# Another prologue, and z and the output alternating between two banks, in a pre-norm attention block on one Trainium2 core

## Chip, cores and metric

One core of a Trainium2 chip. The metric is the device time of one execution in microseconds (us); less is better. Engines: TensorE (PE in the rows; its weight loads are PEld), VectorE (DVE), ScalarE (ACT), GpSimd (POOL) and SyncE (SP), which here only issues DMAs.

## The reference

```python
# x (1, 2048, 256) fp32; 16 heads of 128
def attn(x, W_K, W_Q, W_V, W_O):
    k, q, v = (einsum('ihd,bpd->biph', W, x) for W in (W_K, W_Q, W_V))
    scores = einsum('biph,biqh->biqp', k, q)
    masked = scores * mask - 1e10 * (1 - mask)          # mask = tril(ones)
    a = softmax(masked / sqrt(128), axis=-1)
    z = einsum('biqp,biph->biqh', a, v)                  # then heads side by side
    return einsum('df,bqf->bqd', W_O, z_flat)
x = x + attn(layernorm(x), W_K, W_Q, W_V, W_O)
x = x + einsum('btd,rde->bte', layernorm(x), factors) / sqrt(8) + bias
```

## The kernel before

**Tiles.** The 2048 rows are 16 tiles of 128 rows, in four chunks of four tiles. fp32 operands are split into an f16 high part (made by ScalarE) and the f16 rest (made by VectorE, for weights and probabilities by GpSimd); each product is three f16 matmuls.

**Prologue.** Per chunk c: VectorE takes mean and variance of each tile (`tile_stats`, L740 and L742), ScalarE the root (`first_std`, L647), GpSimd four small Newton steps (`first_newton`, L312 to L319), VectorE normalises four tiles into `xn` (`normalise`, L322; the rows call it `prob`, whose memory it borrows), TensorE transposes them into the banks `z_ps` and `o_ps` (`turn_x`, L472), ScalarE copies them to `xt_hi` (L643) and VectorE the rest to `xt_lo` (L792). Beside it the weights of head 0 are scaled by their largest value: VectorE `head_amax` (L754), TensorE "max" (L441), VectorE, TensorE "spread" (L443), VectorE (L758 to L767), ScalarE scales (`w_s`, L633) and rounds (`w_hi`, L638), GpSimd makes `w_lo` (L381).

**Pieces.** A "piece" is 512 columns of K or Q (`k`, `q`, L451, six matmuls) or four tiles of V (`v`, L460, 24 matmuls) of one head; ScalarE makes its high half (L626), VectorE its low half (L787), and only then may its PSUM bank be written again. Head 0's eight K and Q pieces are made in the prologue, its V pieces after the first scores; the later heads' pieces all use the bank `m_ps`, one piece at most per slot, by the table `IN_SLOT`.

**Loop.** There are 16 slots per head, 256 in all, and 7 more. In slot k TensorE makes the scores of tile k (the tiles of a head in the order 9, 6, 8, 7, 15, 0, 14, 1, 13, 2, 12, 3, 10, 5, 11, 4; tile t has t+1 blocks of 128 columns, L572 to L578), the slot's piece, half of the values of slot k-6 (`values`, L523 to L525), the output of slot k-7 (L589 to L591) and the other half of the values. VectorE takes row maxima (L892, L894), the piece's low half, adds the output of slot k-7 to `acc` (L909) and splits z of slot k-6 (L919, L925). ScalarE makes the piece's high half, the f16 part of the probabilities of slot k-1 (`p_hi`, L694) and the exponentials of slot k (L705). GpSimd makes `p_lo` (L417), and SP issues DMA transposes of both.

**Order.** Each engine's order is written out by hand. `values(k)` starts when `z_ps` has been read (z_lo of slot k-1); `output` starts when z is split and `o_ps` has been added to `acc`. The scores of a head wait for all eight K and Q pieces of the head. After the last head come the second normalisation and the product with the summed factors, mixed into the last slots.

Of the kernel before, what the change touches and what calls it, by code (L numbers as in the profile page):

```python
# [27 lines left out]
def preln_attention_ffn(nc, x, weights, factors, bias, out):  # L28
# [23 lines left out]
    PIECES = [("max", 0, 0), ("spread", 0, 0), ("k", 0, 0), ("q", 0, 0), ("max", 1, 0), ("k", 0, 1), ("spread", 1, 0)]  # L52
    PIECES += [(w, 0, c) for w, c in HEAD_PIECES if (w, 0, c) not in PIECES]
    HEAD0 = len(PIECES)
    V_FIRST = PIECES.index(("v", 0, 0))
    SLOT_PIECE = {}
# [3 lines left out]
    assert set(IN_SLOT.values()) == set(HEAD_PIECES) | {("max", 0), ("spread", 0)}  # L60
    for k in range((H - 1) * QT):
        if k % QT in IN_SLOT:
            w, c = IN_SLOT[k % QT]
            h = k // QT + (2 if w in ("max", "spread") else 1)
            if h < H:
                SLOT_PIECE[k] = len(PIECES)
                PIECES.append((w, h, c))
    AMAX_SLOT, SPLIT_SLOT, LOAD_SLOT = 2, 12, 12
# [58 lines left out]
    def after(what, h, c):  # L127
        return PIECES.index((what, h, c)) + 1

# [25 lines left out]
    with ExitStack() as ctx:  # L155
# [54 lines left out]
        rstd = sb("rstd", [P, QT], F32)  # L210
        f_raw = sb("f_raw", [P, R, KD, D], F32)
# [12 lines left out]
        x_ps = [z_ps, o_ps]  # L224
# [6 lines left out]

        def bank_of(i):

            what, h, c = PIECES[i]
            if i >= HEAD0 or what in ("max", "spread"):
                return "m"
            return "mzom"[c] if what == "v" else (2 * c + (what == "q")) % 4
# [27 lines left out]
        xn_ready = sem("xn_ready")  # L265
# [55 lines left out]
        def normalise(engine, xn, i, t):  # L321
            engine.tensor_scalar(out=xn[:, t, :], in0=acc[:, t, :], scalar1=mean_var[:, i, 0:1], scalar2=rstd[:, i:i + 1],  # L322
                                 op0=ALU.subtract, op1=ALU.mult).then_inc(xn_ready, 1)

        @block.sync
        def _(sp):
# [15 lines left out]
            def slot(k):  # L342
# [23 lines left out]
        def _(pool):  # L366
# [61 lines left out]
        def _(pe):  # L428
            mm = nc.tensor.matmul

            def piece(i):
# [12 lines left out]
                elif what in "kq":  # L444
                    if (what, c) == ("k", 0):
                        pe.wait_ge(w_hi_done, h + 1)
                        pe.wait_ge(w_lo_done, h + 1)
# [6 lines left out]
                else:  # L454
                    for b in range(TPC):
# [9 lines left out]
            def turn_x(c):  # L465
                pe.wait_ge(xn_ready, (c + 1) * TPC)
                for kd in range(KD):
                    if c > 0:
                        pe.wait_ge(xt_hi_done, KD * (c - 1) + kd + 1)
                        pe.wait_ge(xt_lo_done, KD * (c - 1) + kd + 1)  # L470
                    for t in range(TPC):
                        last = nc.tensor.transpose(x_ps[kd][:, t * P:(t + 1) * P],  # L472
# [11 lines left out]
            for r in range(WARM_UP):  # L484
                nc.tensor.transpose(s_ps[:, 3, 0:P], ident32[:, :], ident32[:, :])
# [18 lines left out]
            def head0_values():  # L504
                for i in range(V_FIRST, HEAD0):
                    piece(i)

            def values(k, part):
# [4 lines left out]
                if part == 0:  # L513
# [5 lines left out]
                    if exists(k - 1):  # L519
                        pe.wait_ge(z_hi_ready, tiles(k - 1))  # L520
                        pe.wait_ge(z_lo_ready, tiles(k - 1))
                for b in (range(0, n // 2), range(n // 2, n))[part]:
                    mm(z_ps[:, 0:P], v_hi[:, hp, b, :], pt_hi[:, pt, b0 + b, :], start=(b == 0), stop=False)  # L523
                    mm(z_ps[:, 0:P], v_hi[:, hp, b, :], pt_lo[:, pt, b0 + b, :], start=False, stop=False)  # L524
                    last = mm(z_ps[:, 0:P], v_lo[:, hp, b, :], pt_hi[:, pt, b0 + b, :], start=False, stop=(b == n - 1))  # L525
# [3 lines left out]
            def turn_rows(i):  # L529
                pe.wait_ge(xn_ready, QT + i + 1)  # L530
# [22 lines left out]
            def scores(k):  # L553
# [436 lines left out]
```

## Time and profile before

| | |
|---|---|
| median of 3 runs | 1164.23 us (1162.98 to 1164.34) |
| the profiled execution: own time | 1165.97 us |
| its span, first to last instruction | 1164.2 us |
| busy: PE, DVE, ACT, POOL | 1119.2, 910.4, 765.1, 631.2 us |
| mean granted clock of TensorE | 0.985 of full |

A granted clock of 1.00 is 2.4 GHz, 0.50 is 1.2 GHz. Rows of a timeline give the start and the length of an instruction (or of several alike in a row) and, in brackets, how long its engine was idle before it and which instruction ended that.

### The profile page before, as it was taken

How to read it: one execution, taken by the hardware profiler on the slowest of the kernel's cores; microseconds unless marked ns; L12 is line 12 of the kernel's file. 1: busy time of each engine (PE TensorE's matmuls, PEld its weight loads, DVE VectorE, ACT ScalarE, POOL GpSimd, SP SyncE). 2: the span in 40 equal slices, each digit the busy share in tenths (PEclk: the TensorE clock that was granted, in tenths of full speed). 3: DMA queues.
4: the chain of work that ended last, by engine and by line, in shares of the span. 5: the costliest groups of instructions: out<-in, count | busy, mean ns of one | idle time of the engine just before them, and what ended most of it. 6: DMA issues, size and time to landing. Idle time of an engine off the chain costs nothing.

```text
span 1164.2 us, 30315 instructions
## 1 busy us (share of the span) xinstructions
PE 1119.2 (96%) x11976; PEld 829.2 (71%) x11976; DVE 910.4 (78%) x2504; ACT 765.1 (66%) x1084; POOL 631.2 (54%) x323
## 2 busy tenths in 40 slices
PE   5689999999999999999999999999999999999887
PEld 3447677777777777677777767777776867777676
DVE  7577878778787877878787887878787787778885
ACT  3467676676767667676766767676667767666752
POOL 2155765556565546555554646565565646456552
PEclk7999999999999999999999999999999999999998
DMA  5158778687887978888787788879678877779861
GB/s 185 42 106 151 134 127 156 132 151 137 140 151 131 152 137 147 139 146 139 133 157 130 149 141 150 139 121 169 123 153 132 153 137 134 138 131 146 153 127 59
DMA packets 582507, 159.42 MB, mean 137 GB/s; under 512 B 574048, under 2 KB 580320, under 8 KB 582368
## 3 DMA queue, kind: packets, MB, share of 16 engines
q1 hardware_dynamic: 582368, 157.49, 75.4%
q8 instruction: 97, 1.59, 0.5%
q14 instruction: 42, 0.34, 0.1%
HBM read 12.71 MB, written 2.10 MB: 13 GB/s over the span
## 4 chain that ended last, share of the span: by engine, by line
PE 90%; DVE 6%; ACT 2%; issue 1%; DMA 0%; POOL 0%; DVEq 0%; ACTq 0%
PE m_ps L451 13%; PE z_ps L523 10%; PE z_ps L525 10%; PE z_ps L524 10%; PE s_ps L572 10%; PE s_ps L574 10%; PE s_ps L573 10%; PE m_ps L460 7%; PE o_ps L589 2%; PE o_ps L591 2%; PE o_ps L590 2%; PE s_ps L578 1%; PE s_ps L451 1%; DVE neg_max L894 1%; DVE neg_max_half L892 1%
## 5 line engine op out<-in xcount | busy, mean ns | idle before, releaser
L417 POOL TENSOR_TENSOR p_lo<-prob,p_hi 128x1280 f16<-128x1280 f32 (+15 forms) x256 | 573.0, 2253 | 476.2 <-ACT p_hi L694 476.2
L523 PE MATMUL z_ps<-pt_hi,v_hi 128*128 128x128 f16 x2176 | 391.7, 220 | 7.7 <-DVE z_lo L925 6.4
L524 PE MATMUL z_ps<-pt_lo,v_hi 128*128 128x128 f16 x2176 | 391.8, 220 | 0.0
L525 PE MATMUL z_ps<-pt_hi,v_lo 128*128 128x128 f16 x2176 | 391.7, 220 | 0.0
L705 ACT ACTIVATE prob<-s_ps,exp_bias,c_score 128x1280 f32<-128x1280 f32 (+15 forms) x256 | 322.6, 1260 | 87.1 <-DVE exp_bias L900 87.1
L694 ACT CAST p_hi<-prob 128x1280 f16<-128x1280 f32 (+15 forms) x256 | 279.6, 1092 | 1.9
L523 PEld LDWEIGHTS z_ps<-pt_hi,v_hi 128*128 128x128 f16 x2176 | 214.7, 99 | 31.3 <-issue 13.1
L524 PEld LDWEIGHTS z_ps<-pt_lo,v_hi 128*128 128x128 f16 x2176 | 213.4, 98 | 16.9
L572 PE MATMUL s_ps<-k_hi,q_hi 128*128 128x512 f16 (+3 forms) x640 | 222.4, 348 | 2.8 <-DVE q_lo L787 1.5
L573 PE MATMUL s_ps<-k_lo,q_hi 128*128 128x512 f16 (+3 forms) x640 | 222.4, 347 | 0.0
L574 PE MATMUL s_ps<-k_hi,q_lo 128*128 128x512 f16 (+3 forms) x640 | 219.9, 347 | 0.0
L525 PEld LDWEIGHTS z_ps<-pt_hi,v_lo 128*128 128x128 f16 x2176 | 213.5, 98 | 0.0
L894 DVE TENSOR_REDUCE neg_max<-s_ps 128x1 f32<-128x640 f32 (+7 forms) x256 | 192.3, 751 | 16.6 <-PE s_ps L578 12.7
L892 DVE TENSOR_REDUCE neg_max_half<-s_ps 128x1 f32<-128x1024 f32 x128 | 156.2, 1221 | 23.2 <-PE s_ps L574 21.6
L909 DVE SCALAR_TENSOR_TENSOR acc<-o_ps,out_scale,acc 128x256 f32<-128x256 f32 x256 | 121.6, 475 | 6.2 <-PE o_ps L591 5.9
L919 DVE TENSOR_SCALAR z_hi<-z_ps 128x128 f16<-128x128 f32 x256 | 72.7, 284 | 47.3 <-PE z_ps L525 45.2
L626 ACT ACTIVATE k_hi<-m_ps 128x512 f16<-128x512 f32 x60 | 35.8, 597 | 105.7 <-PE m_ps L451 105.7
L574 PEld LDWEIGHTS s_ps<-k_hi,q_lo 128*128 128x128 f16 x640 | 62.7, 98 | 57.9 <-issue 0.3
L572 PEld LDWEIGHTS s_ps<-k_hi,q_hi 128*128 128x128 f16 x640 | 62.7, 98 | 50.6 <-ACT prob L705 2.4
L573 PEld LDWEIGHTS s_ps<-k_lo,q_hi 128*128 128x128 f16 x640 | 62.7, 98 | 45.6 <-issue 0.6
L626 ACT ACTIVATE v_hi<-m_ps 128x512 f16<-128x512 f32 x62 | 37.0, 597 | 79.3 <-PE m_ps L460 79.3
L787 DVE SCALAR_TENSOR_TENSOR q_lo<-m_ps,q_hi 128x512 f16<-128x512 f32 x60 | 41.5, 692 | 53.3 <-ACT q_hi L626 53.3
(125 smaller groups left out, 1738.8 us busy)
## 6 DMA issues: line engine op xcount, KB each, us to landing
w_raw<-in_weights SPq DMA_DIRECT2D x16, 512.0 KB, 4.7
pt_hi<-p_hi SPq DMA_TRANSPOSE x256, 3.7
pt_lo<-p_lo SPq DMA_TRANSPOSE x256, 3.5
acc<-in_L_attn_x SPq DMA_DIRECT2D x4, 512.0 KB, 6.1
f_raw<-in_L_ffn_factors SPq DMA_DIRECT2D x1, 2048.0 KB, 9.1
out_x<-f_raw SPq DMA_DIRECT2D x16, 128.0 KB, 1.7
bias_row<-in_L_ffn_bias SPq DMA_DIRECT2D x1, 128.0 KB, 9.1
```

What stands on the lines that cost most here:

```text
L417: nc.gpsimd.tensor_tensor(out=p_lo[:, p_place(k), columns(k)], in0=prob[:, p_place(k), columns(k)], in1=p_hi[:, p_place(k), columns(k)], o ...
L451: last = mm(to, w_part(wt, h, "qk".index(what))[:, kd, :], xt[:, kd, c * BANK:(c + 1) * BANK], start=(n == 0), stop=(n == 3 * KD - 1))
L523: mm(z_ps[:, 0:P], v_hi[:, hp, b, :], pt_hi[:, pt, b0 + b, :], start=(b == 0), stop=False)
L524: mm(z_ps[:, 0:P], v_hi[:, hp, b, :], pt_lo[:, pt, b0 + b, :], start=False, stop=False)
L525: last = mm(z_ps[:, 0:P], v_lo[:, hp, b, :], pt_hi[:, pt, b0 + b, :], start=False, stop=(b == n - 1))
L572: mm(s_ps[:, b0 + b, 0:w], q_hi[:, hp, tq], k_hi[:, hp, ks], start=True, stop=False)
L573: mm(s_ps[:, b0 + b, 0:w], q_hi[:, hp, tq], k_lo[:, hp, ks], start=False, stop=False)
L574: last = mm(s_ps[:, b0 + b, 0:w], q_lo[:, hp, tq], k_hi[:, hp, ks], start=False, stop=(b < nb - 1))
L694: nc.scalar.copy(p_hi[:, p_place(k), columns(k)], prob[:, p_place(k), columns(k)]).then_inc(p_hi_ready, 1)
L705: nc.scalar.activation(prob[:, p_place(k), columns(k)], s_ps[:, :, :].rearrange("p b n -> p (b n)")[:, b0 * BANK:b0 * BANK + w], ACT.Exp, ...
L892: v.tensor_reduce(neg_max_half[:, pp:pp + 1], s_flat[:, 0:split], AX.X, ALU.max, negate=True)
L894: v.tensor_reduce(neg_max[:, pp:pp + 1], s_flat[:, split:w], AX.X, ALU.max, negate=True).then_inc(max_done, 1)
```

## The change

Six edits. ScalarE normalises the rows of the prologue as rstd x - mean x rstd, for which GpSimd makes two more small products per chunk. The scores of a tile wait only for the K and Q pieces that this tile reads; head 0's pieces k3, q3, q0 and its four V pieces go into slots 1 to 5, and head 1's pieces into slots 6 to 15, 18 and 19 (`RAMP`). The statistics, the spread and the chunks' transposes stand in another order, with filler transposes (`keep_warm`). The pieces and the second chunk of the prologue use other banks. `w_lo` is made in two halves. In the loop z and the output of one slot lie in one bank, and consecutive slots alternate between two banks; `values(k)` waits for the addition of slot k-2.

```diff
+    PIECES = [("max", 0, 0), ("spread", 0, 0), ("k", 0, 0), ("max", 1, 0), ("k", 0, 1), ("spread", 1, 0), ("k", 0, 2), ("q", 0, 2), ("q", 0, 1)]
+    RAMP = {1: [("k", 0, 3)], 2: [("q", 0, 3)], 3: [("q", 0, 0)], 4: [("v", 0, 0)], 5: [("v", 0, 1), ("v", 0, 2), ("v", 0, 3)],
+            6: [("k", 1, 0)], 7: [("q", 1, 0)], 8: [("k", 1, 1)], 9: [("q", 1, 1)], 10: [("k", 1, 2), ("max", 2, 0)], 11: [("q", 1, 2)],
+            12: [("k", 1, 3), ("spread", 2, 0)], 13: [("q", 1, 3)], 14: [("v", 1, 0)], 15: [("v", 1, 1)], 18: [("v", 1, 2)], 19: [("v", 1, 3)]}
...
+    def needed(k):
+        h = head_of(k)
+        return max(after(w, h, c) for i in range(h * QT, k + 1) for c in range(tile_of(i) // TPC + 1) for w in "kq"
+                   if w == "k" or c == tile_of(i) // TPC)
...
+        zo_ps = [z_ps[:, :], o_ps[:, :]]
+        x_ps = [zo_ps, [s_ps[:, 3, :], s_ps[:, 4, :]], zo_ps, zo_ps]
+        def z_bank(k):
+            return zo_ps[par(k)][:, 0:P]
+        def o_bank(k):
+            return zo_ps[par(k)][:, P:P + D]
...
+        RAMP_BANK = {("k", 0): 0, ("k", 1): 1, ("k", 2): 2, ("q", 2): 3, ("q", 1): 4, ("q", 3): "z", ("q", 0): "o",
+                     ("v", 1): "z", ("v", 2): "o"}
@@ GpSimd, weights_lo
+                for a, b in ((0, 2), (2, 4)):
+                    nc.gpsimd.tensor_tensor(out=w_lo[:, h % W_BUFS, a:b, :], in0=w_s[:, a:b, :], in1=w_hi[:, h % W_BUFS, a:b, :],
+                                            op=ALU.subtract).then_inc(w_lo_done, 1)
@@ GpSimd, first_newton
+                nc.gpsimd.tensor_tensor(out=mean_rstd[:, a:b], in0=rstd[:, a:b], in1=mean_var[:, a:b, 0], op=ALU.mult).then_inc(mean_step, 1)
+                pool.wait_ge(mean_step, 2 * c + 1)
+                nc.gpsimd.tensor_scalar(out=neg_mean_rstd[:, a:b], in0=mean_rstd[:, a:b], scalar1=-1.0, scalar2=None,
+                                        op0=ALU.mult).then_inc(mean_step, 1)
@@ TensorE, prologue
+            keep_warm(WARM_UP)
             head0("max", 0, 0)
+            keep_warm(2)
             head0("spread", 0, 0)
             turn_x(0)
+            keep_warm(16)
+            turn_x(1)
             head0("k", 0, 0)
-            turn_x(1)
-            head0("q", 0, 0)
             head0("max", 1, 0)
+            turn_x(2)
             head0("k", 0, 1)
             head0("spread", 1, 0)
-            turn_x(2)
+            head0("k", 0, 2)
+            head0("q", 0, 2)
             head0("q", 0, 1)
-            head0("k", 0, 2)
-            turn_x(3)
-            head0("q", 0, 2)
-            head0("k", 0, 3)
-            head0("q", 0, 3)
+            turn_x(NC - 1)
@@ TensorE, values and output
-                    if exists(k - 1):
-                        pe.wait_ge(z_hi_ready, tiles(k - 1))
-                        pe.wait_ge(z_lo_ready, tiles(k - 1))
+                    if exists(k - 2):
+                        pe.wait_ge(acc_added, tiles(k - 2))
...
-                if exists(ko - 1):
-                    pe.wait_ge(acc_added, tiles(ko - 1))
@@ ScalarE, prologue
+            def act_normalise(c):
+                act.wait_ge(mean_step, 2 * (c + 1))
+                for t in range(c * TPC, (c + 1) * TPC):
+                    nc.scalar.activation(xn[:, t, :], acc[:, t, :], ACT.Identity, bias=neg_mean_rstd[:, t:t + 1],
+                                         scale=rstd[:, t:t + 1]).then_inc(xn_ready[c], 1)
             first_std(0)
+            act_normalise(0)
+            weights_scaled(0)
             first_std(1)
             weights_hi(0)
             xt_hi_part(0)
+            act_normalise(1)
             first_std(2)
+            xt_hi_part(1)
+            act_normalise(2)
             head0_hi("k", 0)
+            xt_hi_part(2)
+            first_std(3)
             head0_hi("k", 1)
+            head0_hi("k", 2)
+            head0_hi("q", 2)
+            act_normalise(3)
             head0_hi("q", 1)
+            xt_hi_part(NC - 1)
@@ VectorE, prologue from the fifth tile on
             tile_stats(4)
+            head0_lo("max", 0, 0)
             tile_stats(5)
             tile_stats(6)
+            head0_lo("spread", 0, 0)
             tile_stats(7)
...
+            xt_lo_part(0)
+            chunk_rstd(2)
+            tile_stats(12)
+            xt_lo_part(1)
             head_amax(1)
@@ VectorE, slot
                 row_max(k)
+                if k in AMAX_AT:
+                    head_amax(AMAX_AT[k])
                 if k == 0:
+                    xt_lo_part(NC - 1)
+                for i in SLOT_PIECES.get(k - 1 if k < LAG_PV else k, ()):
+                    piece_lo(i)
```

In slots 0 to 5 ScalarE makes the exponentials of the slot ahead of its pieces and VectorE takes the pieces' low halves one slot later; from slot 6 on both stand as before. The weights of head 1 are scaled in slot 3, of head 2 in slot 13.

## Rows read from the trace of the kernel before

**Rows 1.** The page's first part: busy time, share of the span, instructions.
```profile
PE 1119.2 (96%) x11976; PEld 829.2 (71%) x11976; DVE 910.4 (78%) x2504; ACT 765.1 (66%) x1084; POOL 631.2 (54%) x323
```

**Rows 2.** Five stretches: length, busy PE, PEld, DVE, ACT, POOL, granted clock, DMA.
```profile
0.00:43.80 43.80, 24.89 (x110) 15.35 (x111) 30.58 (x86) 17.21 (x32) 9.15 (x30) 0.81 0.41 135
43.80:78.50 34.70, 27.52 (x221) 16.00 (x222) 21.31 (x44) 20.08 (x29) 12.25 (x5) 0.95 0.42 79
78.50:130.00 51.50, 51.41 (x585) 38.94 (x583) 39.92 (x114) 35.94 (x52) 30.01 (x16) 1.00 0.79 141
130.00:1080.00 950.00, 946.82 (x10430) 704.20 (x10428) 754.68 (x2073) 650.85 (x910) 541.49 (x246) 1.00 0.81 141
1080.00:1164.20 84.20, 68.56 (x638) 54.66 (x635) 63.94 (x191) 41.03 (x64) 38.34 (x28) 0.92 0.54 109
```

**Rows 3.** Stretches between changes of TensorE's granted clock, same columns.
```profile
8.90:22.70 13.80, 6.32 (x24) 4.21 (x24) 12.21 (x37) 4.92 (x11) 2.91 (x5) 0.51 0.66 214
22.70:32.90 10.20, 6.67 (x37) 3.41 (x36) 8.66 (x28) 4.07 (x8) 1.26 (x7) 1.00 0.01 4
32.90:36.90 4.00, 3.58 (x15) 2.15 (x14) 2.58 (x6) 2.48 (x6) 0.32 (x2) 0.58 0.01 4
```

**Rows 4.** Timeline of TensorE, prologue and first slots.
```profile
13.22 1.12 PE L472 MATMUL z_ps<-ident,prob 128*128 128x128 f32 x4 [2.48 <-DVE prob L322]
...
19.00 1.01 PE L451 MATMUL s_ps<-xt_hi,w_hi 128*128 128x512 f16 x2 [3.81 <-DVE xt_lo L792]
...
43.82 0.38 PE L572 MATMUL s_ps<-k_hi,q_hi 128*128 128x512 f16 x1 [1.51 <-DVE q_lo L787]
...
54.53 0.59 PE L451 MATMUL m_ps<-xt_hi,w_hi 128*128 128x512 f16 x2 [1.46 <-ACT v_hi L626]
54.96 0.59 PE L451 MATMUL m_ps<-xt_lo,w_hi 128*128 128x512 f16 x2
...
70.11 0.80 PE L451 MATMUL m_ps<-xt_hi,w_hi 128*128 128x512 f16 x2 [2.23 <-DVE top_diag L776]
...
78.54 0.27 PE L572 MATMUL s_ps<-k_hi,q_hi 128*128 128x256 f16 x1
```

**Rows 5.** Timeline of VectorE, prologue.
```profile
5.16 0.39 DVE L740 BATCH_NORM_STATS2 stats<-acc 128x6 f32<-128x256 f32 x1
...
11.81 1.35 DVE L322 TENSOR_SCALAR prob<-acc,mean_var,rstd 128x256 f32<-128x256 f32 x4
...
14.40 3.30 DVE L322 TENSOR_SCALAR prob<-acc,mean_var,rstd 128x256 f32<-128x256 f32 x4
17.62 0.68 DVE L792 TENSOR_TENSOR xt_lo<-z_ps,xt_hi 128x512 f16<-128x512 f32 x1
...
20.09 1.21 DVE L754 TENSOR_REDUCE amax<-w_raw 128x4 f32<-128x1024 f32 x1
```

**Rows 6.** Timeline of ScalarE, prologue and first slots.
```profile
11.93 1.71 ACT L633 ACTIVATE w_s<-w_raw,w_scale 128x256 f32<-128x256 f32 x4 [0.31 <-DVE w_scale L767]
...
21.75 0.60 ACT L626 ACTIVATE k_hi<-s_ps 128x512 f16<-128x512 f32 x1 [1.33 <-PE s_ps L451]
...
47.40 1.42 ACT L705 ACTIVATE prob<-s_ps,exp_bias,c_score 128x1280 f32<-128x1280 f32 x1 [3.15 <-DVE exp_bias L900]
...
48.94 1.26 ACT L694 CAST p_hi<-prob 128x1280 f16<-128x1280 f32 x1
...
82.60 0.57 ACT L705 ACTIVATE prob<-s_ps,exp_bias,c_score 128x256 f32<-128x256 f32 x1
```

**Rows 7.** Timeline of GpSimd, prologue.
```profile
8.12 0.19 POOL L316 TENSOR_SCALAR nr<-nr_var 128x4 f32<-128x4 f32 x1
8.40 0.20 POOL L319 TENSOR_TENSOR rstd<-nr,rstd 128x4 f32<-128x4 f32 x1
...
14.79 2.12 POOL L381 TENSOR_TENSOR w_lo<-w_s,w_hi 128x1024 f16<-128x1024 f32 x1 [0.42 <-ACT w_hi L638]
```

**Rows 8.** TensorE's waits from 1080 us on: total us, times, longest us.
```profile
PE z_ps L523 <- DVE z_lo L925: 5.8, 6, 2.5
```

More of the change, by code:

```diff
@@ L60, in preln_attention_ffn, with amax_slot, split_slot, load_slot @@
     assert set(IN_SLOT.values()) == set(HEAD_PIECES) | {("max", 0), ("spread", 0)}
+    SLOT_PIECES = {}
     for k in range((H - 1) * QT):
-        if k % QT in IN_SLOT:
+        own = list(RAMP.get(k, []))
+        if k >= QT and k % QT in IN_SLOT:
             w, c = IN_SLOT[k % QT]
[L64 to L68, printed above, removed]
+            own.append((w, k // QT + (2 if w in ("max", "spread") else 1), c))
+        own = [p for p in own if p[1] < H]
+        SLOT_PIECES[k] = range(len(PIECES), len(PIECES) + len(own))
+        PIECES += own
+    assert len(set(PIECES)) == len(PIECES) == H * (len(HEAD_PIECES) + 2)
+    def amax_slot(h):
+        return {2: 9}.get(h, (h - 2) * QT + 2)
+    def split_slot(h):
+        return {1: 3, 2: 13}.get(h, (h - 2) * QT + 12)
+    def load_slot(h):
+        return split_slot(h - 1) + 1
+    AMAX_AT, SPLIT_AT, LOAD_AT = ({f(h): h for h in range(a, H)} for f, a in ((amax_slot, 2), (split_slot, 1), (load_slot, 2)))
     W_BUFS = 3
@@ L230, in wo_part @@
             return buffer[:, h % W_BUFS, 3, :]
+        RAMP_BANK = {("k", 0): 0, ("k", 1): 1, ("k", 2): 2, ("q", 2): 3, ("q", 1): 4, ("q", 3): "z", ("q", 0): "o",
+                     ("v", 1): "z", ("v", 2): "o"}
         def bank_of(i):
             what, h, c = PIECES[i]
-            if i >= HEAD0 or what in ("max", "spread"):
-                return "m"
-            return "mzom"[c] if what == "v" else (2 * c + (what == "q")) % 4
+            return RAMP_BANK.get((what, c), "m") if h == 0 else "m"
         def bank(i):
@@ L264, in preln_attention_ffn @@
         newton_step = sem("newton_step")
-        xn_ready = sem("xn_ready")
+        mean_step = sem("mean_step")
+        xn_ready = [sem(f"xn_ready{c}") for c in range(NC)]
+        xn2_ready = sem("xn2_ready")
         xt_full = sem("xt_full")
@@ L454, in piece @@
                 else:
+                    if c == 0:
+                        pe.wait_ge(w_lo_done, 2 * h + 2)
                     for b in range(TPC):
@@ L465, in turn_x @@
             def turn_x(c):
[L466 removed]
+                pe.wait_ge(xn_ready[c], TPC)
                 for kd in range(KD):
[L468 to L470 removed]
+                    before = {2: 0, 3: 2}.get(c)
+                    if before is not None:
+                        pe.wait_ge(xt_hi_done, KD * before + kd + 1)
+                        pe.wait_ge(xt_lo_done, KD * before + kd + 1)
                     for t in range(TPC):
[L472 removed]
+                        last = nc.tensor.transpose(x_ps[c][kd][:, t * P:(t + 1) * P],
                                                    xn[:, c * TPC + t, kd * P:(kd + 1) * P], ident32[:, :])
@@ L585, in output @@
                 pe.wait_ge(z_lo_ready, tiles(ko))
-                if exists(ko - 1):
-                    pe.wait_ge(acc_added, tiles(ko - 1))
                 zp, h = par(ko), head_of(ko)
-                mm(o_ps[:, 0:D], z_hi[:, zp, :], wo_part(w_hi, h), start=True, stop=False)
-                mm(o_ps[:, 0:D], z_hi[:, zp, :], wo_part(w_lo, h), start=False, stop=False)
-                mm(o_ps[:, 0:D], z_lo[:, zp, :], wo_part(w_hi, h), start=False, stop=True).then_inc(out_full, 1)
+                mm(o_bank(ko), z_hi[:, zp, :], wo_part(w_hi, h), start=True, stop=False)
+                mm(o_bank(ko), z_hi[:, zp, :], wo_part(w_lo, h), start=False, stop=False)
+                mm(o_bank(ko), z_lo[:, zp, :], wo_part(w_hi, h), start=False, stop=True).then_inc(out_full, 1)
             def slot(k):
                 scores(k)
-                if k == 0:
-                    head0_values()
-                if k in SLOT_PIECE:
-                    piece(SLOT_PIECE[k])
+                for i in SLOT_PIECES.get(k, ()):
+                    if PIECES[i] == ("k", 0, NC - 1):
+                        pe.wait_ge(xt_hi_done, KD * NC)
+                        pe.wait_ge(xt_lo_done, KD * NC)
+                    piece(i)
                 values(k - LAG_PV, 0)
```

143 lines of the change are left out of this document (51 added, 92 removed).

## The prediction, made before the change was run

> **What bounds the kernel now.** I read the page's first part before anything else: TensorE is busy for 96% of the span and no other engine for more than 78% [rows 1]. Then I cut the span into stretches [rows 2]. From 78.5 to 1080 us TensorE stands idle for 3.3 us of 1001.5: this part is bound by TensorE's own work, and whatever TensorE has done ahead of it comes off the end. Up to the first scores at 43.8 us it is busy for 24.9 us, and part of that at half its clock: the granted clock is 0.51 from 8.9 to 22.7 us and 0.58 from 32.9 to 36.9 [rows 3]. From 43.8 to 78.5 it is idle for another 7.2 us. After 1080 it is idle for 15.6 us; there VectorE is as busy as TensorE (63.9 against 68.6 of 84.2 us). So there are two places to win: the first 78.5 us, and a little of the last 84. The timeline of TensorE [rows 4] gives the marks that I compare: chunk 0 is transposed at 13.22, the first K piece starts at 19.00, the first scores at 43.82, and slot 7 (tile 1, 256 columns) at 78.54.
>
> I follow the changed order by hand to the start of slot 7, with durations from the rows, and compare there, correcting for pieces not yet made.
>
> **Unit prices.** A K or Q piece: two products of 512 columns follow each other by 0.43 us (54.53 to 54.96 [rows 4]), so six take 1.3 us, and scores take 0.22 us per 512 columns and part. Its high half takes 0.6 us [rows 6], its low half 0.7 us (the nearest row is xt_lo, 0.68, also 512 columns out of PSUM [rows 5]). Exponentials: 0.57 us for 256 columns and 1.42 for 1280 [rows 6], so 0.83 us more per 1000 columns: 2.06 for 2048. p_hi: 1.26 for 1280 [rows 6].
>
> **ScalarE's normalisation.** The trace before has no Identity with scale and bias from tiles. Bounds per chunk of four: 1.71 us (four copies with a scale, w_s) and 2.28 us (four times 0.57, exponentials of the same width, scale and bias) [rows 6]. The four w_s overlap by some 0.1 us each, so I take four at 0.48: 1.9 us. VectorE's four cost 1.35 alone, but 3.30 in chunk 1 [rows 5], which lies over GpSimd's w_lo [rows 7]. GpSimd's two products per chunk cost 0.28 us each, the distance of its Newton steps [rows 7].
>
> **Chunks 0 and 1.** Newton ends at 8.6 [rows 7], the products at 9.2, ScalarE's normalisation at 11.1, where VectorE's ended at 13.16: transposing begins 2.0 us earlier. The spread is read one tile of statistics (0.5 us) and the variances earlier, so w_s runs from 11.2 instead of 11.93 to 12.9, then the root and w_hi to 14.2, and xt_hi of chunk 0 to 15.3. The root for chunk 1 waits on ScalarE until w_s is done: Newton and products of chunk 1 end at 15.0. From 15.3 to 17.2 ScalarE normalises chunk 1 (VectorE was done at 17.7). GpSimd's halves of w_lo (2.12 in all) end at 16.1 and 17.2. TensorE transposes chunk 1 at 17.3 to 18.4 and makes k0 at 18.4 to 19.7. So far the lead is small: what VectorE loses, ScalarE gains.
>
> **Chunks 2 and 3.** VectorE: xt_lo(1) to 19.7, amax of head 1 (1.21 [rows 5]) to 20.9, two tiles of statistics, k0's low half at 21.9, "max" to 23.0, a tile, the variances of chunk 3 at 23.7, xt_lo(2) to 25.0. ScalarE: normalises chunk 2 at 19.3 to 21.3, k0's high half, xt_hi(2) at 22 to 23. TensorE: k1 at 22.4, then k2, q2, q1 from 25.0 to 28.9. Newton for chunk 3 runs from 25.2 to 26.9; ScalarE normalises it behind q2's high half, 28.3 to 30.2; TensorE transposes it until 31.3. The first scores start at 31.4, which is 12.4 us earlier, with three of the eight pieces of head 0 (3.9 us) still to make.
>
> **Slots 0 to 6.** Here is what takes the place of the waits removed:
> - Scores 0 and 1 end at 34.3; k3 waits for xt_lo(3), behind the row maxima of slot 0 on VectorE (before, exponentials started 3.6 us after the first scores [rows 4, 6]; the maxima end just ahead of that, at 34.9): k3 at 36.2.
> - Scores 2, q3, scores 3, q0 then run without a gap to 43.0. Scores 4 (tile 15) need q3's low half, which stands behind exponentials 1 and 2 and p_hi(0) on ScalarE: 44.1.
> - Scores 5 need q0's low half, behind the maxima of 2048 columns: 49.1. The fourth V piece needs the bank of the first, whose high half comes after the 2.06 us of exponentials 4: 52.7.
> - Scores 6 end at 56.5, k0 of head 1 at 57.8, values 0 at 59.5. Slot 7 starts at 59.5.
>
> That is 19.0 us before 78.54. Before, five pieces of head 1 and a "max" were done by then; here it is one piece: 4 x 1.3 + 0.2 = 5.4 us of TensorE are owed. Net 13.6 us. A bound from both sides: ScalarE has hardly a gap from 41 to 55, so one exponential and one p_hi more on the path (3.8 us) is the worse end; the waits of slots 2 to 5 hidden (1 + 1 + 1 us) the better.
>
> **Slots 10, 12 and 19.** Each holds two pieces in the same bank `m_ps`, so the second waits until ScalarE and VectorE have emptied it. The trace before shows this turn once, between V and head 1's K: 1.46 us at 54.53 [rows 4]. Three of them: 4.4 us given back. The bounds are nothing (if I read the order wrongly) and 2.23 us each, the longest wait for this bank, at 70.11 [rows 4].
>
> **z and output alternating.** The wait of `values` for z_lo is replaced by one for an addition that stands ahead of that z_lo in VectorE's order, so it can't come later; behind it are queued the output and the next scores. TensorE waits here for 5.8 us after 1080 [rows 8] and 1 us or less before. The first half of the values moves into that wait, but the output behind it needs the same z_lo, and VectorE is nearly full there. Between 0 and 5.8 I take 1.5 us.
>
> **The rest** costs nothing on the path: w_lo in two halves adds one start to GpSimd (54% busy), weaker waits of scores only remove, and the weights of head 2, whose load moves from slot 0 to slot 4 on SP's queue, behind the transposes of slot 3, are first read in slot 9, five slots of over 4 us later.
>
> Sum against the profiled execution's span: 1164.2 - 19.0 + 5.4 + 4.4 - 1.5 = 1153.5 us. Its own time lies 1.8 us above its span, but the median of the runs (1164.23) is the span itself, so I forecast 1153.5 for the median.
>
> **The clock.** After the idle before 8.6 us the clock is low in the changed order too. In the trace it was full again from 22.7 [rows 3], after products from 19.00 and a run of transposes; I count on TensorE's long run from 11.2 (eight transposes, sixteen fillers) to bring it back before 17. The Trainium skill ("TensorE: Matmul & The Clock Gate", Part 4: PE-mode transpose) says that the full clock doesn't engage for transposes; by that rule the fillers are wasted, and the trace, where products and transposes are mixed ahead of each return, doesn't decide it.
>
> **Rivals.**
> 1. *The clock is low for longer.* If it stays low to k0, the transposes of chunk 1 (1.12 us for four at the low level [rows 4]) and k0 cost 2.3 us more, of which 1 lies on the path through xt_lo(1) and the later VectorE work. If it falls once more in the ramp, as it did at 32.9 [rows 3], the 4.0 us stretch loses half: 2. Together 1156.5. For it: waits of 1 to 2 us in slots 1 to 5; against it: the stretch from 43.8 to 78.5 us, with waits of 1.46 and 2.23 us in it [rows 4], still had 0.95 [rows 2].
> 2. *ScalarE sets the ramp.* It makes exponentials, p_hi, seven pieces, and head 1's weights (2.8 us) between 37 and 59 us. Queued one step worse, 3.8 us are lost: 1157.3.
> 3. *The turns are hidden and the end gains more:* no stall in slots 10, 12, 19, or 3 to 4 us at the end: 1149.
> 4. *The head start is not kept*, since GpSimd's p_lo and SP's transposes lag behind TensorE: about 1163. Against it: GpSimd idles for 43% of the loop [rows 2], and values follow six slots behind.
> 5. *Slower:* the turns of slots 10, 12, 19 find VectorE a whole slot behind (some 4.3 us, the time from first scores to the end over 263 slots): 3 x 5.8 = 17.4 instead of 4.4, which gives 1166.5. It decides from 5.0 us a turn on, (13.6 + 1.5) / 3. Against it: the longest wait of that kind is 2.23.
>
> **Chances.** The forecast has 0.52, rival 1 0.17, rival 2 0.13, rival 3 0.11, rival 4 0.04, rival 5 0.03. The measurement can tell about 0.2%, 2.3 us. Faster: 0.52 + 0.17 + 0.13 + 0.11 = 0.93; within: 0.04; slower: 0.03. The range reaches past rival 3 and past rival 2, to hold both bounds of the ramp: 1147.5 to 1159.
>
> **What would show it.** First scores near 31.4 us and slot 7 near 59.5; four Identity activations in 1.9 us; the granted clock full by 17; waits of TensorE on `m_ps` near 1.5 us three times (after k2 and k3 of head 1 and the fourth V piece); the waits for z_lo gone or moved to the output line; from there to 1080 us nothing new. It is wrong if first scores come after 35, if slot 7 starts after 63, or if TensorE's idle time between 80 and 1070 us grows by more than 5 us.

## The result: 1147.1 us, and the profile after

The changed kernel takes 1147.1 us (median of 4 runs, 1146.44 to 1147.38) beside 1164.28 us for the kernel before; the ratio is 0.9853, 95% interval 0.9836 to 0.987. I had forecast 1153.5 us with a range of 1147.5 to 1159: the sign was right, but the gain, 17.2 us, was 6.5 us larger than the 10.7 forecast, and the time lies 0.4 us below the range.

The first part of the page after stands beside [rows 1]:

```profile
PE 1110.6 (97%) x11994; PEld 828.5 (72%) x11994; DVE 902.3 (79%) x2488; ACT 771.2 (67%) x1100; POOL 635.5 (55%) x347
```

TensorE's busy time fell by 8.6 us although it runs 18 instructions more. The five stretches after, cut at the first scores, at slot 7, and 950 us apart as in [rows 2] (same columns: length, busy time of PE, PEld, DVE, ACT, POOL, granted clock, DMA):

```profile
0.00:31.16 31.16, 21.43 (x110) 16.41 (x111) 20.09 (x65) 18.64 (x38) 8.90 (x38) 0.89 0.52 173
31.16:59.06 27.90, 23.95 (x216) 15.03 (x214) 20.33 (x43) 23.29 (x35) 13.89 (x7) 1.00 0.45 86
59.06:110.50 51.44, 48.38 (x500) 34.43 (x498) 37.22 (x103) 32.05 (x48) 26.34 (x14) 1.00 0.76 137
110.50:1060.50 950.00, 947.45 (x10474) 707.10 (x10473) 756.67 (x2074) 652.79 (x916) 545.81 (x260) 1.00 0.82 141
1060.50:1145.20 84.70, 69.43 (x703) 55.50 (x701) 68.03 (x205) 44.46 (x67) 40.52 (x29) 0.98 0.63 123
```

The first two stretches end 12.64 and 19.44 us earlier. TensorE's timeline of the prologue and the ramp has the marks of [rows 4]:

```profile
11.07 1.11 PE L512 MATMUL z_ps<-ident,prob 128*128 128x128 f32 x4 [1.36 <-ACT prob L696]
...
12.83 3.62 PE L526 MATMUL s_ps<-ident 128*128 128x128 f32 x16
16.80 1.21 PE L512 MATMUL s_ps<-ident,prob 128*128 128x128 f32 x8 [0.35 <-ACT prob L696]
17.84 0.59 PE L488 MATMUL s_ps<-xt_hi,w_hi 128*128 128x512 f16 x2
...
31.16 0.38 PE L609 MATMUL s_ps<-k_hi,q_hi 128*128 128x512 f16 x1
...
36.01 0.59 PE L488 MATMUL m_ps<-xt_hi,w_hi 128*128 128x512 f16 x2 [1.81 <-issue]
...
43.84 0.38 PE L609 MATMUL s_ps<-k_hi,q_hi 128*128 128x512 f16 x1 [0.92 <-issue]
...
49.10 0.22 PE L609 MATMUL s_ps<-k_hi,q_hi 128*128 128x128 f16 x1 [1.12 <-issue]
...
59.06 0.27 PE L609 MATMUL s_ps<-k_hi,q_hi 128*128 128x256 f16 x1
```

Chunk 0 is transposed at 11.07 (before 13.22), the first scores start at 31.16 (43.82), slot 7 at 59.06 (78.54). The granted clock over the same part, beside [rows 3]:

```profile
10.10:16.80 6.70, 5.38 (x24) 4.99 (x25) 4.86 (x21) 6.69 (x15) 3.38 (x8) 0.51 0.44 148
...
17.00:18.00 1.00, 1.00 (x9) 0.93 (x9) 0.55 (x3) 0.39 (x1) 0.62 (x4) 0.96 1.07 366
18.00:31.00 13.00, 8.76 (x49) 4.78 (x47) 9.13 (x24) 8.71 (x19) 1.82 (x9) 1.00 0.32 104
```

TensorE's waits from slot 7 to 125 us (total us, times, longest us) are the three turns in `m_ps` that I had forecast:

```profile
PE m_ps L480 <- DVE k_lo L829: 1.6, 1, 1.6
PE m_ps L488 <- DVE v_lo L829: 1.5, 1, 1.5
PE m_ps L478 <- ACT k_hi L662: 1.5, 1, 1.5
```

**Where the time came from.** The most useful reading needs no view of its own: each slot's scores end with one mask matmul, so the lead of one kernel over another, slot by slot, is the difference of its start times in the two timelines. In us:

```
start of the mask matmul in slot:   0     7     11    13    20    36    100   240   253   255   end of span
before - after                    12.65 19.48 16.61 13.63  9.41 10.06 11.31 14.05 18.29 14.21  19.0
```

The lead rises to 19.5 in the ramp, and the owed pieces and the turns take it down to 9.4 by slot 20: the prologue's net worth, forecast as 9.2 (19.0 - 5.4 - 4.4). Then come two gains that the forecast had at 1.5 together: 4.64 us from slot 20 to slot 240, evenly over the heads, and 4.8 after the last scores. In the last head the lead swings and is back at 14.2 by slot 255: both kernels wait there for VectorE, 5.5 us before and 5.1 after. (By spans the gain is 19.0, by medians 17.2: the profiled execution of before lies 1.7 us above its median.)

The even gain is nowhere in the waits. It is found in a slot of index 12 of a head, here of the fourth head, where no piece lies between the scores and the values. TensorE's timeline of the kernel before:

```profile
303.86 0.22 PE L578 MATMUL s_ps<-mask_b,ident_b 128*128 128x128 bf16 x1
304.16 0.22 PE L523 MATMUL z_ps<-pt_hi,v_hi 128*128 128x128 f16 x1
304.21 0.22 PE L524 MATMUL z_ps<-pt_lo,v_hi 128*128 128x128 f16 x1
```

VectorE, the same kernel and moment:

```profile
303.72 0.29 DVE L925 SCALAR_TENSOR_TENSOR z_lo<-z_ps,z_hi 128x128 f16<-128x128 f32 x1
```

And TensorE and VectorE in the same slot of the changed kernel:

```profile
293.48 0.22 PE L615 MATMUL s_ps<-mask_b,ident_b 128*128 128x128 bf16 x1
293.54 0.22 PE L559 MATMUL z_ps<-pt_hi,v_hi 128*128 128x128 f16 x1
```

```profile
293.35 0.29 DVE L954 SCALAR_TENSOR_TENSOR z_lo<-o_ps,z_hi 128x128 f16<-128x128 f32 x1
```

Matmuls of 128 columns start 0.06 us apart, but a row gives each 0.22. Before, the values start 0.30 us after the mask, 0.15 behind the end of z_lo (304.01): 0.24 us lost. Most of it lies under the row's 0.22, so the profile counts it as busy. After, they start 0.06 behind the mask, while z_lo still runs (to 293.64), which now reads the other bank, `o_ps`. Over a head the loss is 0.25 us in index 12 and 0.06 in index 2, the two slots that `IN_SLOT` leaves empty; fifteen heads make 4.6. In index 2 z_lo ends 0.02 us ahead of the mask (slot 66: 329.48 and 329.50), and the values still start only at 329.63, again 0.15 us behind its end: that lag alone makes the 0.06.

### The profile page after: what moved, and what is told of

It is laid out like the page before. It is cut to its first block, busy times and chain, and to the rows that moved or that the text cites. A ratio compares the mean times of both kernels' runs of the same rounds, so it can differ in the third digit from the quotient of the medians.

```text
span 1145.2 us, 30133 instructions
## 1 busy us (share of the span) xinstructions
PE 1110.6 (97%) x11994; PEld 828.5 (72%) x11994; DVE 902.3 (79%) x2488; ACT 771.2 (67%) x1100; POOL 635.5 (55%) x347
## 4 chain that ended last, share of the span: by engine, by line
PE 92%; DVE 4%; ACT 2%; issue 1%; DMA 0%; POOL 0%; DVEq 0%; ACTq 0%
PE m_ps L488 14%; PE s_ps L609 10%; PE s_ps L611 10%; PE s_ps L610 10%; PE z_ps L559 7%; PE z_ps L560 7%; PE z_ps L561 7%; PE m_ps L499 7%; PE o_ps L561 3%; PE o_ps L560 3%; PE o_ps L559 3%; PE z_ps L624 1%; PE s_ps L615 1%; PE z_ps L626 1%; PE z_ps L625 1%; PE o_ps L624 1%
## 5 line engine op out<-in xcount | busy, mean ns | idle before, releaser
L559 PE MATMUL z_ps<-pt_hi,v_hi 128*128 128x128 f16 x1600 | 281.1, 219 | 1.5 <-DVE acc L938 1.5
L561 PE MATMUL z_ps<-pt_hi,v_lo 128*128 128x128 f16 x1600 | 281.1, 219 | 0.0
L560 PE MATMUL z_ps<-pt_lo,v_hi 128*128 128x128 f16 x1600 | 281.1, 219 | 0.0
L559 PEld LDWEIGHTS z_ps<-pt_hi,v_hi 128*128 128x128 f16 x1600 | 157.7, 99 | 9.8 <-issue 1.8
L560 PEld LDWEIGHTS z_ps<-pt_lo,v_hi 128*128 128x128 f16 x1600 | 156.5, 98 | 6.8
L561 PEld LDWEIGHTS z_ps<-pt_hi,v_lo 128*128 128x128 f16 x1600 | 156.5, 98 | 0.0
L559 PE MATMUL o_ps<-pt_hi,v_hi 128*128 128x128 f16 x576 | 108.9, 219 | 2.3 <-DVE acc L938 2.3
L561 PE MATMUL o_ps<-pt_hi,v_lo 128*128 128x128 f16 x576 | 108.9, 219 | 0.0
L560 PE MATMUL o_ps<-pt_lo,v_hi 128*128 128x128 f16 x576 | 108.9, 219 | 0.0
L610 PEld LDWEIGHTS s_ps<-k_lo,q_hi 128*128 128x128 f16 x640 | 62.7, 98 | 45.3
```

The lines of the kernel that those rows point to most:

```text
L559: mm(z_bank(k), v_hi[:, hp, b, :], pt_hi[:, pt, b0 + b, :], start=(b == 0), stop=False)
L560: mm(z_bank(k), v_hi[:, hp, b, :], pt_lo[:, pt, b0 + b, :], start=False, stop=False)
L561: last = mm(z_bank(k), v_lo[:, hp, b, :], pt_hi[:, pt, b0 + b, :], start=False, stop=(b == n - 1))
L610: mm(s_ps[:, b0 + b, 0:w], q_hi[:, hp, tq], k_lo[:, hp, ks], start=False, stop=False)
```

## The experiments

Fourteen experiments follow, with medians in us; the kernel before had 1164.75 beside a1 to a4, 1164.51 beside b1 to b4, 1164.78 beside c0 to c3, and 1165.99 beside d1 and d2. "Lead" below is the difference of mask matmuls, as above.

**a1: the old wait put back.** In `values` of the changed kernel, added to the new wait:

```diff
+                    if exists(k - 1):
+                        pe.wait_ge(z_hi_ready, tiles(k - 1))
+                        pe.wait_ge(z_lo_ready, tiles(k - 1))
```

> The changed kernel, but values of slot k wait again for z_lo of slot k-1 (banks still alternate). Theory V (the excess over the forecast is this wait, partly hidden under modelled ends): 4.6 us lost in the loop, 0.31 per head in the two slots without a piece (index 12 and 2), and about 5 us after the last head's start: about 1156.5 us. Rival R (the alternation is worth the 1.5 us of the forecast, the excess comes from another edit or the clock at the end): 1148.6 us.

Measured: 1157.53, ratio 0.9938 (0.9926 to 0.9951). It loses 0.53 us per head against the changed kernel, all of it in slots of index 2 and 12, and 10.9 us of span: more than the alternation's whole worth. So the wait carries the gain; the alternating banks are what allows the weaker wait. Why 0.53 and not 0.31, c2 tells.

**a2: the output's old wait put back.**

```diff
+                if exists(ko - 1):
+                    pe.wait_ge(acc_added, tiles(ko - 1))
```

> The changed kernel, but the output of slot k waits again for the addition of slot k-1 to acc. Theory V: no effect, 1146.6 to 1147.6 us. Theory O (it was the output's wait whose removal gave the excess): 1152 to 1157 us.

Measured: 1146.74, ratio 0.9844, span 1144.6 beside 1145.2: nothing.

**a3: the alternation alone**, in the kernel before, with its own prologue:

```diff
-                    if exists(k - 1):
-                        pe.wait_ge(z_hi_ready, tiles(k - 1))
-                        pe.wait_ge(z_lo_ready, tiles(k - 1))
+                    if exists(k - 2):
+                        pe.wait_ge(acc_added, tiles(k - 2))
...
-                    mm(z_ps[:, 0:P], v_hi[:, hp, b, :], pt_hi[:, pt, b0 + b, :], start=(b == 0), stop=False)
+                    mm(z_bank(k), v_hi[:, hp, b, :], pt_hi[:, pt, b0 + b, :], start=(b == 0), stop=False)
...
-                if exists(ko - 1):
-                    pe.wait_ge(acc_added, tiles(ko - 1))
```

> The kernel before with the alternating banks and their waits alone, old prologue. Theory V: 1164.3 - 9.6 = 1154.7 us, with the loop shorter by 0.31 us per head. Rival R: 1164.3 - 1.5 = 1162.8 us.

Measured: 1156.56, ratio 0.9926 (0.9914 to 0.9939). That is 1.9 us above the 1154.7 expected. The lead of this kernel over the kernel before is nothing at slot 0, 4.60 at slot 240, 9.2 at the end. The changed kernel leads it by a constant 9.44 from slot 24 to slot 252. The two parts add up: prologue 9.4, alternation 8.2 by medians (1164.75 - 1156.56; the two profiled spans differ by 1 us more, and c0 tells why).

**a4: VectorE normalises the prologue's rows again**, ScalarE does not; the rest of the new prologue stays:

```diff
+            def normalise_chunk(c):
+                dve.wait_ge(newton_step, 4 * (c + 1))
+                for t in range(c * TPC, (c + 1) * TPC):
+                    normalise(v, xn, t, t, xn_ready[c])
```

> The changed kernel, but VectorE normalises the prologue's rows again, in its new order. If VectorE's order sets the prologue: 1.3 us more per chunk on it and over 3 in the chunk that lies over GpSimd's w_lo, some 4.5 us later first scores, 1151.5 us. Rival: ScalarE's 2.1 us per chunk were as dear, so no difference: 1147 us.

Measured: 1149.01, ratio 0.9864; 1.97 us are lost by slot 0 and stay. ScalarE's normalising is worth 2 of the 12.6 us by which the first scores come earlier, less than half of what I had expected: VectorE's chunk 1 took 3.06 us here, but the others 1.35 to 1.38.

**b1: without the sixteen fillers** behind the transposes of chunk 0:

```diff
-            keep_warm(16)
```

> The changed kernel without the 16 filler transposes between the transposes of chunks 0 and 1. If the fillers bring the clock back (it was full from 17.0 us): transposes of chunk 1 and the first K piece at the low level, first scores some 0.5 to 1 us later, 1147.5 to 1148 us. If transposes don't raise the clock, or nothing on the path hangs on it: 1147 us, with the same granted clock.

Measured: 1147.59, ratio 0.9858; 1.13 us lost at slot 0 and constant up to slot 253 (0.9 at the end), though too little for the medians to tell. Granted clock, same columns as above:

```profile
17.00:22.00 5.00, 4.61 (x15) 2.58 (x15) 3.41 (x7) 3.62 (x9) 1.62 (x7) 0.50 1.07 360
22.00:24.00 2.00, 2.00 (x12) 1.73 (x13) 1.90 (x8) 1.28 (x3) 0.00 (x0) 0.75 0.14 44
24.00:31.00 7.00, 5.07 (x25) 2.26 (x22) 4.28 (x13) 3.93 (x9) 1.22 (x6) 1.00 0.00 0
```

Without them the clock stays at 1.2 GHz until about 23 us, with them until 17.

**b2: all eight pieces of head 0 ahead of the first scores**, as before, the rest new:

```diff
-    RAMP = {1: [("k", 0, 3)], 2: [("q", 0, 3)], 3: [("q", 0, 0)], 4: [("v", 0, 0)], 5: [("v", 0, 1), ("v", 0, 2), ("v", 0, 3)],
+    RAMP = {4: [("v", 0, 0)], 5: [("v", 0, 1), ("v", 0, 2), ("v", 0, 3)],
```

> The changed kernel, but all eight K and Q pieces of head 0 come ahead of the first scores, which wait for them all. If the early scores are what the prologue gains by: first scores near 38 us and slot 7 near 63, 4 us lost, 1151 us. If ScalarE sets slots 0 to 6 anyway: 1147 us.

Measured: 1155.67, ratio 0.9921 (0.9908 to 0.9933); first scores at 40.27 instead of 31.16, 7.84 us lost from slot 6 on. That is twice what I had expected. Not all of it is the order alone: in this trace the granted clock is 0.50 from 32.7 to 36.1 us and 0.51 from 46.3 to 49.8, where the changed kernel has 1.00. TensorE is busy for 2.73 and 3.50 us of these stretches, and half of that, 3.1 us, is an estimate of the most that the lower clock cost. Even without these 3.1 us, letting the scores start on what they read is the largest part of the prologue's gain that was tried (a4 2.0, b1 1.1).

**b3: in slots from 6 on, a second piece goes behind the values**, on all three engines:

```diff
                 values(k - LAG_PV, 1)
+                for i in second_pieces(k):
+                    piece(i)
```

> The changed kernel, but where a slot from 6 on has two pieces, the second one follows the values instead of the first piece (slots 10, 12, 19). If the three turns in one bank cost what their waits show (1.5, 1.6, 1.5 us): 3.5 to 4.5 us faster, 1142.5 to 1143.5 us. If the wait only moves: 1147 us.

Measured: 1142.59, ratio 0.9816 (0.9803 to 0.983); 3.99 us gained by slot 24 and kept. TensorE's waits in the same stretch are down to two short ones, which the changed kernel's list doesn't have:

```profile
PE m_ps L495 <- DVE top_diag L829: 0.6, 1, 0.6
PE m_ps L495 <- DVE v_lo L840: 0.2, 1, 0.2
```

So the turns that I priced at 4.4 us were real, and could be had back.

**b4: ScalarE makes the second normalisation as well.** This kernel also holds the edit of b3, which its expectation doesn't say; it is to be read against b3.

```diff
+            def second_normalise(i):
+                act.wait_ge(mean2_step, i // LN2_PART + 1)
+                nc.scalar.activation(xn2[:, ORDER[i], :], acc[:, ORDER[i], :], ACT.Identity, bias=neg_mean_rstd[:, i:i + 1],
+                                     scale=rstd[:, i:i + 1]).then_inc(xn2_ready, 1)
...
-                    normalise(v, xn2, i, ORDER[i], xn2_ready)
```

> The changed kernel, but the second normalisation too runs on ScalarE. If VectorE's queue, with single normalisations of up to 2.7 us in it, makes TensorE's 3.7 us of waiting for additions in the last head: 2 to 4 us faster, 1143 to 1145 us. If something else ends last there: 1147 us.

Measured: 1139.87, ratio 0.979 (0.9777 to 0.9803), the shortest of all: 2.7 us less than b3, within its 2 to 4. **c3** is the same edit in the changed kernel without b3's:

> The changed kernel with one edit: ScalarE makes the second normalisation too (an Identity activation with scale and bias per row), in place of VectorE's single operations of up to 2.7 us. The second pieces of the ramp stay where the changed kernel has them. If the gain of the earlier run with both edits adds up from its two parts, this one is worth 2.7 us by itself: 1144.4; the loop up to slot 240 is the changed kernel's within 0.3 us, and all of the difference lies after slot 250. If the two act on one another, the time is within 1 us of the changed kernel's.

Measured: 1144.01, ratio 0.982 (0.9807 to 0.9833): 3.1 us. Up to slot 252 it is the changed kernel to 0.01 us; 4.24 are gained by the masks of slots 253 and 254, where the changed kernel's output additions stand behind VectorE's normalisation (one took 2.73 us), and 0.9 are given back after the last scores. Parts of 4.5 and 3.1 make 7.2 together.

**c0: the kernel before once more.**

> The kernel before, unchanged, for a second profile of it. If the low granted clock near its end (0.88 of full over the last 44 us of the first profile) belongs to the kernel, this profile shows it again, its span lies 17 to 18 us above that of the changed kernel, and the 4.2 to 4.8 us that the end gained hold a clock that has fallen. If it belonged to that one execution, the clock is above 0.95 there and the tail from the last scores to the end is 1 to 2 us shorter than the 44.4 us of the first profile. I lean to the first.

Measured: 1164.3, ratio 0.9993 (0.9984 to 1.0002). From the last scores to the end it took 42.9 us at a clock of 0.92, where the first profile had 44.4 at 0.88. So the low clock at the end belongs to the kernel, and how low it goes varies by 1.5 us from one execution to the next.

**c1: in the kernel before, another slot left empty.**

```diff
-               9: ("q", 3), 10: ("spread", 0), 11: ("v", 0), 13: ("v", 1), 14: ("v", 2), 15: ("v", 3)}
+               9: ("q", 3), 10: ("spread", 0), 12: ("v", 0), 13: ("v", 1), 14: ("v", 2), 15: ("v", 3)}
```

> The kernel before with the first V piece of the next head in the twelfth-index slot instead of the eleventh, so that the slots without a piece are indices 2 and 11 of a head instead of 2 and 12. Theory: the wait of the values for z_lo of the slot before shows only where no piece lies ahead of it; then index 12 loses its 0.25 us against the alternating kernel and index 11 takes up a loss of 0.1 to 0.3 us instead, and the time stays within 2 us of the kernel before (1164.3). Rival: the loss at index 12 comes from the tile whose values stand there (tile 14, 15 blocks) or from the weights that ScalarE scales in that slot; then index 12 keeps its 0.25 us and index 11 none.

Measured: 1166.41, ratio 1.0018 (1.0009 to 1.0027). Against a3, index 11 now loses 0.43 us a head (it is 0.91 us shorter, where the 24 matmuls of the piece that left it take 1.34), index 12 nothing (1.34 longer, the piece alone), and index 2 still 0.06. The loss follows the empty slot, and neither the tile nor the weights' scaling. It is larger there than the 0.1 to 0.3 that I had said, the time is 2.1 us above 1164.3 where I had said at most 2, and the loss is large enough for TensorE's waits from 130 to 1060 us to list it:

```profile
PE o_ps L589 <- DVE z_lo L925: 3.8, 14, 0.3
```

Index 11 multiplies the values of the one-block tile 0, whose first half is empty, so here it is the output that stands first behind z_lo. It starts 0.32 us behind the end of z_lo, where the values needed 0.15; what makes up the rest was not tried.

**c2: the old wait instead of the new one**, the banks still alternating:

```diff
-                    if exists(k - 2):
-                        pe.wait_ge(acc_added, tiles(k - 2))
+                    if exists(k - 1):
+                        pe.wait_ge(z_hi_ready, tiles(k - 1))
+                        pe.wait_ge(z_lo_ready, tiles(k - 1))
```

> The changed kernel, its values waiting for z_hi and z_lo of the slot before instead of the addition of two slots before (the wait that the kernel before has, nothing more; the banks still alternate). Theory: the whole worth of the alternation is this wait, so the time is that of the changed kernel and 8 to 9 us more, 1155.5 to 1156.5, with 0.3 us a head in the loop. The run that had both waits lost 0.53 us a head and ended at 1157.5; if the extra 0.2 us a head is the price of the second wait as an instruction, it is gone here; if the alternating banks themselves make the wait dearer, it is still here and the time is 1157 to 1158.

Measured: 1155.81, ratio 0.992 (0.9907 to 0.9934), with 0.245 us a head in index 12 and 0.062 in index 2: the kernel before to the hundredth. The alternation's whole worth is this wait. In both slots the values start 0.15 us behind the end of z_lo here, as before, and 0.26 in a1: the extra 0.23 us a head of a1 was the price of one wait more, though long met, in front of the same instruction.

**d1 and d2: the old wait in part of the kernel**, as in c2, for k below 240 (the first fifteen heads) or from 240 on:

```diff
+                    if k < TILES - QT:          # d2: k >= TILES - QT
+                        if exists(k - 1):
+                            pe.wait_ge(z_hi_ready, tiles(k - 1))
+                            pe.wait_ge(z_lo_ready, tiles(k - 1))
+                    elif exists(k - 2):
```

> The changed kernel with the old wait of the values (for z_hi and z_lo of the slot before) in the first fifteen heads only; the last head and the end keep the new wait. If the 8 to 9 us of the alternation are two separate sums, this one gives back the 4.6 us of the loop and nothing after it: 1147.1 + 4.6 = 1151.7, the distance to the changed kernel constant from slot 240 to the last scores and the end as short as there (39.6 us after the last scores, 40.2 at most). If a late loop shifts something at the end, the end differs by more than 1 us as well.

> The changed kernel with the old wait of the values in the last head and after it only. If the two sums are separate, the loop up to slot 240 is that of the changed kernel within 0.3 us, and the rest comes back at the end: 1147.1 + 3.6 = 1150.7 (3 to 6 us). Sub-question: whether this is the wait itself or the clock behind it. If it is the wait alone, TensorE's busy time after the last scores stays at 29.5 us and its idle time grows by 3 to 4; if the clock falls behind the wait of 2.5 us just after the last scores, the busy time of the same 273 instructions grows by 1 to 4 us and the idle time by 1 to 2 only.

Measured: 1152.52, ratio 0.9888 (0.9872 to 0.9905), and 1150.66, ratio 0.9871 (0.9856 to 0.9886). The lead of the changed kernel, in us:

```
start of the mask matmul in slot:   0     20    36    100   240   253   255   end of span
c2 (everywhere)                    0.95  1.07  1.37  2.61  5.31  9.63  5.48  11.2
d1 (first fifteen heads)           0.80  0.94  1.25  2.51  5.25  5.72  5.78   5.6
d2 (last head and end)             0.42  0.45  0.45  0.45  0.45  2.82  0.21   3.6
```

The two sums are separate. (The 0.4 to 0.95 at slot 0, where the kernels don't differ yet, is what single executions vary by.) What the wait costs after the last scores is seen in the stretch from there to the end, in turn of the kernel before, the changed kernel, d1 and d2:

```profile
1119.80:1164.20 44.40, 33.67 (x273) 27.82 (x270) 28.71 (x91) 15.45 (x30) 13.89 (x15) 0.88 0.31 78
```

```profile
1105.60:1145.20 39.60, 29.49 (x273) 24.66 (x270) 28.02 (x87) 14.21 (x28) 13.92 (x15) 1.00 0.31 83
```

```profile
1111.40:1150.80 39.40, 29.46 (x272) 24.63 (x269) 28.04 (x87) 14.21 (x28) 13.92 (x15) 0.99 0.34 83
```

```profile
1105.80:1148.80 43.00, 32.50 (x273) 27.02 (x270) 28.55 (x91) 15.45 (x30) 13.89 (x15) 0.92 0.31 81
...
1108.80:1112.80 4.00, 2.55 (x17) 2.11 (x18) 3.90 (x12) 3.47 (x8) 1.96 (x1) 0.71 0.24 47
1112.80:1116.80 4.00, 4.00 (x34) 3.82 (x33) 2.50 (x5) 0.27 (x1) 4.00 (x5) 0.50 0.73 136
```

From the changed kernel to d2 the stretch grows by 3.4 us, and 3.0 of it is busy time of the same 273 instructions: behind the waits that follow the last scores (one of 2.27 us for x2t among them, 1.25 in the changed kernel) the clock is low, in the last two rows. Idle time grows by 0.4 only. Single executions don't order strictly by this: a1, with the wait, had a clock of 0.96 in that stretch, and so had a2 and a3 without it; the changed kernel has its low stretch (0.50 from 1095.7 to 1099.1) ahead of the last scores. The stretch from the last mask to the end can be compared over all fourteen traces in which VectorE makes the second normalisation: the six with the old wait at the end (before, c0, c1, a1, c2, d2) take 41.8 to 45.3 us, the eight without it 39.1 to 40.9. On average that is 3.9 us, 2.9 of them busy time of TensorE. So at the end the wait is paid mostly through the clock. What was not tried is holding the clock up there with other work while the wait stays.

## Why the prediction missed, point by point

**The step that failed** is the term for z and the output alternating: "TensorE waits here for 5.8 us after 1080 [rows 8] and 1 us or less before. (...) Between 0 and 5.8 I take 1.5 us." It measured 8.2 (a3), beyond its upper bound: 4.6 in the loop, where nothing stood, and 3.6 at the end (d2, by medians), where 1.5 stood. Two things were left out. First, "1 us or less before" was read from the waits, and they don't show a gap that fits under a matmul's row: 4.6 us in the loop were counted as busy; of its 950 us the stretch of [rows 2] has TensorE busy for 946.82. The Trainium skill ("Perfetto Trace Analysis", section Identifying the Most-Contended Engine) warns that TensorE's busy share is no good measure of how close a kernel is to its roofline, because its instructions are pipelined, and takes MFU (the arithmetic done as a share of the peak) and the share of weight loads instead. This trace bears it out for the weight loads: in 950 us of loop the weight loads rose from 704.20 to 707.10 us, 0.41%, close to the 0.49% that 4.64 us are, where the busy time rose by 0.07%. Second, I priced the wait of the end as a wait; [rows 2] had a clock of 0.92 in the last stretch, and I put no term to it. Of the 3.4 us by which d2 lengthens the end, 3.0 are busy time at the lower clock, and 2.9 of 3.9 over the fourteen traces. I had expected the output behind the same z_lo to keep most of the 5.8; the waits after 1060 bear that out in part:

```profile
PE m_ps L579 <- ACT x2t L729: 4.0, 4, 1.3
PE o_ps L559 <- DVE acc L938: 2.3, 2, 2.2
PE z_ps L624 <- DVE z_lo L954: 2.0, 4, 0.8
PE s_ps L570 <- DVE f_raw L355: 1.6, 1, 1.6
PE z_ps L559 <- DVE acc L938: 1.5, 1, 1.5
```

Of the 5.8 us for z_lo, 2.0 moved to the output line, and 3.8 came back as waits for the additions, new in the last head: where VectorE is late, the weaker wait is not free either. With 8.2 in place of 1.5 the sum would have been 1164.2 - 19.0 + 5.4 + 4.4 - 8.2 = 1146.8.

**ScalarE's normalisation** was right: four in 1.9 us forecast, 2.07 measured, within the bounds. ScalarE after, beside [rows 6]:

```profile
8.94 2.07 ACT L696 ACTIVATE prob<-acc,neg_mean_rstd,rstd 128x256 f32<-128x256 f32 x4 [1.98 <-POOL neg_mean_rstd L422]
10.92 1.69 ACT L669 ACTIVATE w_s<-w_raw,w_scale 128x256 f32<-128x256 f32 x4
```

**The ramp** came as forecast but for one wait: first scores 31.16 (31.4 forecast), the waits ahead of k3 (1.81, at 36.01) and of the scores at 43.84 and 49.10 (0.92 and 1.12; forecast at 36.2, 44.1 and 49.1), slot 7 at 59.06 (59.5). The wait forecast for the fourth V piece at 52.7 did not come: it starts at 52.27 with none. **The pieces owed and the turns** were right: the net of 19.0, 5.4 and 4.4 was 9.2, measured 9.4; three turns of 1.5, 1.6 and 1.5 us, 1.46 each forecast, shown real by b3.

**The clock** was full from 17 on, as forecast, and stayed so up to 1095.7. TensorE ran nothing but transposes from 11.07 until it rose, and b1, without the fillers, has it at 0.50 up to 22 us and loses 1.13 us, close to the 1 us that rival 1 gave for a low clock up to k0. The rule weighed ahead of the result (the Trainium skill, "TensorE: Matmul & The Clock Gate", Part 4: PE-mode transpose), by which the fillers would be wasted, doesn't hold for these fp32 transposes; the measurement decides. The trace of the kernel before could have decided it too, against what the prediction says: it starts with 24 filler transposes, ahead of any product. In its rows for 2.6 to 5.2 us and for 5.9 to 6.4 us, the number behind the bar is the busy time and the next the mean length in ns:

```profile
L485 PE MATMUL s_ps<-ident 128*128 128x128 f32 x14 | 3.2, 425 | 2.4 <-POOL mask_b L376 2.4
```

```profile
L485 PE MATMUL s_ps<-ident 128*128 128x128 f32 x7 | 0.9, 273 | 0.0
```

A transpose at 14.13 us, at a granted clock of 0.50, takes 421 ns, and one in the changed kernel between 17.1 and 17.8, at 1.00, takes 273. By these lengths transposes alone had raised the clock before 5.9 us (its own records begin at 5.51 and don't show the rise itself).

**The rivals.** 1 and 2 (a longer low clock, ScalarE setting the ramp) did not come. 3 was nearest, 1149, and half right: the turns were not hidden, but the end did gain more, and the loop with it. 4 and 5 fell with slot 20, where the lead was 9.4. What the prediction named as the sign of error ("from there to 1080 us nothing new") is where it failed, in the direction it had not looked.

## What to carry to other kernels

On a saturated TensorE, do not take "no wait listed" for "no wait": compare the starts of the same instruction, slot by slot, or look at the spacing of matmuls where nothing lies between a product and its consumer on another engine; 0.3 us a head were hidden here at 99.7% busy. Price a wait near the end of the kernel with the clock behind it (here 2.9 of 3.9 us), not with its length alone. And start a loop on the first operands that it reads: b2 loses 7.8 us without that, up to 3.1 of them perhaps by a lower clock; the turns that the later pieces then made took 4 us back, until a second piece was moved behind the values (b3).

## What the runs showed of the hardware that was not expected

One semaphore wait more in front of a TensorE instruction, although already met, cost 0.11 us each time where nothing lay ahead to hide it (a1 against c2: 0.113 us a head in index 2 and in index 12). The second normalisation as single VectorE operations took between 0.4 and 2.73 us for the same 256 columns in the last head, where ScalarE's took 0.6 (b4). The same 273 instructions of TensorE after the last scores took 29.5 to 33.7 us of busy time, at a granted clock of 1.00 to 0.88. And fp32 transposes alone brought the granted clock from 0.50 to 1.00, in the changed kernel at 17 us; without sixteen of them (b1) it came at 23.
